# A graph attention block: scores with nodes as output rows, low products last, layer products around the extra count, the last output tile in two widths

**Profile.** The page is one execution under the profiler, slowest core; times in us unless marked ns, Lnnn a source line. Parts: engine busy times, 40 slices in busy tenths (PEclk is TensorE's granted clock), DMA queues, the critical chain, the costliest instruction groups (busy, mean ns, idle before and its releaser), DMA issues. The chain is left out here.

```text
span 990.3 us, 14405 instructions
## 1 busy us (share of the span) xinstructions
PE 959.0 (97%) x5560; PEld 890.0 (90%) x5560; DVE 760.1 (77%) x1062; ACT 365.5 (37%) x524; POOL 22.0 (2%) x34
## 2 busy tenths in 40 slices
PE   6899999999999999999999999999999999999996
PEld 3667764999999999999999999999999869999996
DVE  5999998799999749997998998988878183233232
ACT  1344433112222134555555465465464461001000
POOL 1000000000000000001001000010010000000000
PEclk9999999999999999999999999999999999999999
DMA  6124172254344381216317136138632173223201
GB/s 184 22 51 148 33 244 82 95 162 154 99 158 129 113 232 65 80 51 130 90 39 163 56 88 120 52 90 280 197 93 72 47 187 122 108 79 110 76 32 32
DMA packets 60889, 108.10 MB, mean 109 GB/s; under 512 B 17212, under 2 KB 44445, under 8 KB 59686
## 3 DMA queue, kind: packets, MB, share of 16 engines
q1 hardware_dynamic: 42884, 66.34, 22.2%
q0 software_dynamic: 4048, 18.60, 7.9%
q10 hardware_dynamic: 13906, 22.47, 7.1%
HBM read 80.31 MB, written 27.08 MB: 108 GB/s over the span
## 5 line engine op out<-in xcount | busy, mean ns | idle before, releaser
L1239 PE MATMUL ps<-R_W 125*125 125x193 f32 x2400 | 397.8, 327 | 5.0 <-ACT R_XIN L678 3.9
L1239 PEld LDWEIGHTS ps<-R_W 125*125 125x125 f32 x2400 | 391.3, 188 | 8.7 <-ACT R_XIN L678 7.6
L663 ACT ACTIVATE R_W<-R_EXP,s 125x1250 f32<-125x1250 f32 x120 | 161.2, 1344 | 162.8 <-PE ps L1239 98.3
L944 DVE SCALAR_TENSOR_TENSOR R_W<-R_W,R_CNT 125x1250 f32<-125x1250 f32 x120 | 174.5, 1454 | 3.9 <-DVE R_EXP L933 2.0
L903 DVE CUSTOM_DVE_ANT_0 R_ROWS<-R_MASK,R_ROWS 125x1250 bf16<-125x1250 bf16 x100 | 138.6, 1455 | 4.5 <-ACTq L616 4.5
L1161 PE MATMUL ps<-Wl_hi,x_hi 128*125 128x384 f32 x360 | 122.7, 341 | 0.0
L1161 PE MATMUL ps<-Wl_hi,x_lo 128*125 128x384 f32 x360 | 122.2, 340 | 0.0
L1161 PE MATMUL ps<-Wl_lo,x_hi 128*125 128x384 f32 x360 | 122.2, 340 | 0.0
L1310 PE MATMUL ps<-Wo_hi,xs_hi 128*125 128x384 f32 x324 | 109.5, 338 | 0.3 <-PE ps L1288 0.3
L1310 PE MATMUL ps<-Wo_lo,xs_hi 128*125 128x384 f32 x324 | 109.2, 337 | 0.0
L1310 PE MATMUL ps<-Wo_hi,xs_lo 128*125 128x384 f32 x324 | 109.2, 337 | 0.0
(11 more groups left out here) (143 smaller groups left out, 798.4 us busy)
## 6 DMA issues: line engine op xcount, KB each, us to landing
xs_dram<-R_XIN POOLq DMA_DIRECT2D x18, 625.0 KB, 10.2
h_dram<-R_HOUT ACTq DMA_DIRECT2D x30, 336.0 KB
R_W<-h_dram SPq DMA_DIRECT2D x12, 840.0 KB
R_ROWS<-as_dram SPq DMA_DIRECT2D x12, 625.0 KB, 4.1
R_EXP<-u_dram SPq DMA_DIRECT2D x6, 1250.0 KB, 6.4
R_X<-u_dram SPq DMA_DIRECT2D x6, 1250.0 KB, 5.6
R_ROWS<-in_W_all SPq DMA_DIRECT2D x18, 384.0 KB, 3.3
Wo_sb<-in_W_out POOLq DMA_DIRECT2D x1, 6912.0 KB, 27.8
```

The lines of the kernel that those rows point to most:

```text
L663: nc.scalar.activation(prob[r % PSLOTS], expo[:, r % XSLOTS], ACT.Exp, bias=s02[:, r % NT, ds(2 * p + r // NT, 1)]).then_inc(S["exp_done"], 1)
L944: nc.vector.scalar_tensor_tensor(out=prob[r % PSLOTS], in0=prob[r % PSLOTS], scalar=HUGE, in1=cntT[:, r % NT], op0=ALU.min, op1=ALU.mult). ...
L1239: ins = mm(ps[0:PT, o:o + HW], prob[r % PSLOTS][:, t * PT:(t + 1) * PT], hB[:, q, j], start=(j == 0 and t % 2 == 0), stop=(j == NT - 1), s ...
```

**Timings so far.**

| | before |
|---|---|
| median of 3 runs (lowest to highest) | 992.59 us (992.36 to 992.59) |
| profiled execution: its own time | 991.97 us |
| its span | 990.3 us |
| TensorE products busy | 959.0 us (97%) |
| TensorE weight loads busy | 890.0 us (90%) |
| VectorE busy | 760.1 us (77%) |
| ScalarE busy | 365.5 us (37%) |
| granted TensorE clock, mean | 0.995 |

**Reference program.**

```python
x1 = relu(x @ W_ah + b_ah)
def gat_conv(x, src, dst, W, a_src, a_dst, b):
    h = (x @ W).reshape(N, H, C)
    as_n = (h * a_src).sum(-1)
    ad_n = (h * a_dst).sum(-1)
    e = leaky_relu(as_n[src] + ad_n[dst], 0.2)
    m = segment_max(e, dst)
    p = exp(e - m[dst])
    s = segment_sum(p, dst)
    alpha = p / (s[dst] + 1e-16)
    return segment_sum(alpha[:, :, None] * h[src], dst).reshape(N, H * C) + b
xs = [relu(gat_conv(x1, src, dst, W, a_s, a_d, b)) for W, a_s, a_d, b in three layers]
y = relu(concatenate(xs, axis=1) @ W_out + b_out)
out = layernorm(x + y)      # per node, over 768 features
```

**Change tried.**

- The scores of a block are ten products, one for each tile of nodes, with x1 as the weights and V's 24 columns streaming, in place of three with V as the weights and up to 500 nodes streaming. VectorE copies them from PSUM as rows of nodes, and TensorE's transposes, now the other way round, make the 24 rows for DRAM, which ScalarE copies out.
- In the first layer tile, the products with the low half of x1 come after all others.
- Before the extra count TensorE makes three blocks of the layer products of tile 1, and after its matrix product the next two blocks and four blocks of tile 2. Before, five blocks of tile 1 came after it.
- In all output tiles the 768 columns are split 512 + 256 instead of 384 + 384. In the last tile all of the first width is made before the second, and VectorE's bias, relu, residual and statistics go width by width.

```diff
--- before.py
+++ after.py
@@ -41,6 +41,7 @@
 X1_ORDER = [(m, 0) for m in range(KT)] + [(m, g) for m in range(KT) for g in (1, 2)]
 X1_STEPS = KT * len(X1_ORDER)
 HALF = D // 2
+WIDTHS = ((0, BANK), (BANK, D))
 HW = C + 1
 PAIRS = LH // 2
 DEFER = LH - 2
@@ -267,7 +268,7 @@
         names = """edges_in small_in consts_made edges_f reach_sb reachT_ps ab_sb rows_ps table_sb
             turn_ps turn_sb ones_ready win_done acc_free stage_sb mask_mm mask_ready
             more_in more_chain more_read more_ones more_ps more_stage more_mm more_mask
-            v_made x1_lo asad_ps asadT_ps asadT_sb as_stored
+            v_made x1_lo asad_ps asad_sb asadT_ps asadT_sb as_stored
             max_made scores_ready b_pair_sb uT_ps uT_sb u_stored
             late_moved w_in w_hi w_lo h_ps h_sb x_ready exp_done p_ready p_used hB_ones
             rsum_sb rinv_sb out_evac attT_ps attT_sb xs_stored xs_free u_used wo_in
@@ -596,10 +597,14 @@
                     act.wait_ge(S["win_done"], NW)
                     round_w(0)
             act.wait_ge(S["v_made"], 2 * HEADS * KT * LAYERS)
-            act.wait_ge(S["asad_ps"], KT)
-            for g, (t0, w) in enumerate(GROUPS):
-                nc.scalar.copy(asadT[:, t0 * PT:(t0 + w) * PT], bank(2 + g)[0:2 * LH, 0:w * PT]).then_inc(S["asadT_sb"], 1)
             round_w(1)
+
+            def scores_out():
+
+                act.wait_ge(S["asadT_ps"], 1)
+                for g, (t0, w) in enumerate(GROUPS):
+                    nc.scalar.copy(asadT[:, t0 * PT:(t0 + w) * PT], bank(5 + g)[0:2 * LH, 0:w * PT]
+                                   ).then_inc(S["asadT_sb"], 1)
 
             act.sem_inc(S["exp_done"], XSLOTS)
 
@@ -647,6 +652,7 @@
                     if t == ROUND_AT and 1 <= n < PARTS - 1:
                         round_w(n + 1)
                     if n == 0 and t == 0:
+                        scores_out()
                         more_masks()
                     if n == PARTS - 1 and t - EXP_AT in (0, 1):
                         exp_tile(0, t - EXP_AT)
@@ -883,10 +889,11 @@
                 dve.wait_ge(S["asad_ps"], m + 1)
                 nc.vector.tensor_tensor(x1_lo[:, m], x1T[:, m], x1_hi[:, m].bitcast(f32), ALU.subtract
                                         ).then_inc(S["x1_lo"], 1)
+            nc.vector.tensor_copy(asad[:], bank(4)[0:PT, 0:NT * 2 * LH].rearrange("p (t h) -> p t h", t=NT)
+                                  ).then_inc(S["asad_sb"], 1)
             more_counts()
 
-            dve.wait_ge(S["asadT_ps"], 1)
-            link(nc.vector.tensor_copy(asad[:], bank(7)[0:PT, 0:NT * 2 * LH].rearrange("p (t h) -> p t h", t=NT)))
+            dve.wait_ge(S["asad_sb"], 1)
             nc.vector.tensor_scalar(s08[:], asad[:, :, 0:LH], 1.0 - SLOPE, None, ALU.mult)
             link(nc.vector.tensor_scalar(s02[:], asad[:, :, 0:LH], SLOPE, None, ALU.mult))
             dve.sem_inc(S["scores_ready"], 1)
@@ -1036,18 +1043,20 @@
                 i = t % 2
                 if 2 <= t + 1 < NT:
                     rest_xs(t + 1)
-                dve.wait_ge(S["y_ps"], t + 1)
-                y_ps = ps[0:PT, (1 - i) * 2 * BANK:(2 - i) * 2 * BANK].rearrange("p (c f) -> p c f", c=2)[:, :, 0:HALF]
-                ins = nc.vector.tensor_tensor(yt[:, i].rearrange("p (c f) -> p c f", c=2), y_ps,
-                                              boB.rearrange("p (c f) -> p c f", c=2), ALU.add)
-                ins.then_inc(S["y_sum"], 1)
-                dve.wait_ge(S["y_sum"], t + 1)
+                y_ps = ps[0:PT, (1 - i) * 2 * BANK:(1 - i) * 2 * BANK + D]
                 dve.wait_ge(res_in[i], 16 * (t // 2 + 1))
-                nc.vector.scalar_tensor_tensor(out=yt[:, i], in0=yt[:, i], scalar=0.0, in1=xres[:, i],
-                                               op0=ALU.max, op1=ALU.add).then_inc(S["res_used"], 1)
-                dve.wait_ge(S["res_used"], t + 1)
-                for c in range(2):
-                    ins = nc.vector.bn_stats(stats[:, c], yt[:, i, c * HALF:(c + 1) * HALF])
+                for part, (f0, f1) in enumerate(WIDTHS if t == NT - 1 else ((0, D),)):
+                    dve.wait_ge(S["y_ps"], t + 1 + part)
+                    nc.vector.tensor_tensor(yt[:, i, f0:f1], y_ps[:, f0:f1], boB[:, f0:f1], ALU.add).then_inc(S["y_sum"], 1)
+                    dve.wait_ge(S["y_sum"], t + 1 + part)
+                    nc.vector.scalar_tensor_tensor(out=yt[:, i, f0:f1], in0=yt[:, i, f0:f1], scalar=0.0,
+                                                   in1=xres[:, i, f0:f1], op0=ALU.max, op1=ALU.add).then_inc(S["res_used"], 1)
+                    dve.wait_ge(S["res_used"], t + 1 + part)
+                    if t == NT - 1:
+                        ins = nc.vector.bn_stats(stats[:, part], yt[:, i, part * HALF:(part + 1) * HALF])
+                if t < NT - 1:
+                    for c in range(2):
+                        ins = nc.vector.bn_stats(stats[:, c], yt[:, i, c * HALF:(c + 1) * HALF])
                 link(ins)
                 nc.vector.bn_aggr(mv[:, i], stats[:].rearrange("p c s -> p (c s)")).then_inc(S["stat_done"], 1)
                 dve.wait_ge(S["std_done"], t + 1)
@@ -1138,9 +1147,9 @@
             def scores(k):
 
                 pe.wait_ge(S["turn_sb"], x1_whole(k))
-                for g, (t0, w) in enumerate(GROUPS):
-                    ins = mm(ps[0:2 * LH, (2 + g) * BANK:(2 + g) * BANK + w * PT], V[:, k], x1T[:, k, t0 * PT:(t0 + w) * PT],
-                             start=(k == 0), stop=(k == KT - 1))
+                for t in range(NT):
+                    ins = mm(bank(4)[0:PT, t * 2 * LH:(t + 1) * 2 * LH], x1T[:, k, t * PT:(t + 1) * PT], V[:, k],
+                             start=(k == 0 and t == 0), stop=(k == KT - 1), skip_group_check=True)
                 ins.then_inc(S["asad_ps"], 1)
 
             for s in range(half_way, X1_STEPS):
@@ -1154,33 +1163,46 @@
 
                 place = bank((2 * (n % 2) + t) % 4)[0:PT, 0:HALF]
                 for k in blocks:
-                    if n == 0 and t == 0:
-                        pe.wait_ge(S["x1_lo"], k + 1)
-                        pe.wait_ge(S["w_lo"], 1)
                     for i, (xx, ww) in enumerate(((x1_hi, Wl_hi), (x1_hi, Wl_lo), (x1_lo, Wl_hi))):
                         ins = mm(place, xx[:, k, t * PT:(t + 1) * PT], ww[n][:, k],
                                  start=(k == 0 and i == 0), stop=(k == blocks[-1] and i == 2), skip_group_check=True)
                 return ins
 
+            def h_first():
+
+                place = bank(0)[0:PT, 0:HALF]
+                pe.wait_ge(S["w_lo"], 1)
+                for k in range(KT):
+                    for ww in (Wl_hi, Wl_lo):
+                        mm(place, x1_hi[:, k, 0:PT], ww[0][:, k], start=(k == 0 and ww is Wl_hi), stop=False)
+                for k in range(KT):
+                    pe.wait_ge(S["x1_lo"], k + 1)
+                    ins = mm(place, x1_lo[:, k, 0:PT], Wl_hi[0][:, k], start=False, stop=(k == KT - 1))
+                return ins
+
             def scores_turn():
 
-                pe.wait_ge(S["asadT_sb"], len(GROUPS))
-                for t in range(NT):
-                    ins = nc.tensor.transpose(bank(7)[0:PT, t * 2 * LH:(t + 1) * 2 * LH], asadT[:, t * PT:(t + 1) * PT],
-                                              ident[0:2 * LH, 0:2 * LH])
+                pe.wait_ge(S["asad_sb"], 1)
+                for g, (t0, w) in enumerate(GROUPS):
+                    for t in range(w):
+                        ins = nc.tensor.transpose(bank(5 + g)[0:2 * LH, t * PT:(t + 1) * PT], asad[:, t0 + t],
+                                                  ident[0:PT, 0:PT])
                 ins.then_inc(S["asadT_ps"], 1)
 
             def more_counts():
 
                 pe.sem_inc(S["more_mm"], 1)
                 more, each = passes(pe)
-                pe.wait_ge(S["h_sb"], 2)
+                pe.wait_ge(S["h_sb"], 3)
                 with pe.Fori(0, more) as t:
                     with pe.Fori(0, each) as w:
                         nth = t * NW + w
+                        h_products(0, 1, range(KT // 2))
+                        pe.wait_ge(S["asadT_sb"], len(GROUPS))
                         pe.wait_ge(S["more_ones"], nth + 1)
                         edge_products(bank(7)[0:PT, 256:256 + MC], ones_more, True, True).then_inc(S["more_ps"], 1)
-                        h_products(0, 1, range(KT - 1))
+                        h_products(0, 1, range(KT // 2, KT - 1))
+                        h_products(0, 2, range(KT - 2))
                         pe.wait_ge(S["more_stage"], nth + 1)
                         pe.wait_ge(S["more_mask"], 2 * nth + 1)
                         mask_block(stage_more, 4, S["more_mm"])
@@ -1197,8 +1219,8 @@
                     pe.wait_ge(S["w_lo"], n + 1)
                 for t in range(NT):
                     pe.wait_ge(S["h_sb"], NT * n + t + 1)
-                    first = KT - 1 if n == 0 and t == 1 else 0
```

(48 more changed lines are left out.)

**Outcome.** The edit cost 0.62% of the run time.

The changed kernel takes 998.21 us (median of 4 runs, 997.72 to 999.26) where the kernel before takes 992.48 us beside it (4 runs, 992.08 to 992.59): a ratio of 1.0062, 95% interval 1.0047 to 1.0076, so it is slower by 0.6%, about 6 us. The profiled execution has a span of 996.3 us, 6.0 more than before, and a mean granted clock of 0.988.

What follows compares the result with a forecast made beforehand. The prediction took TensorE as the bound, held by loading the next weights: 992.6 + 20.2 (widths) + 7.1 (scores) - 2.7 (extra count) - 1.6 (end) = 1015.6 us. Range 987 to 1019 us; slower 0.59.

Steps and rivals of the forecast that it cites:

- Widths: Output tiles: the 256-column product stays at its load's 174 ns, so a 512+256 pair takes 390 for 349 ns; +20.2 us.
- Scores: Scores stage: 120 records at 0.166 us, each a load and a 24-column stream, take 19.9 us for 12.77; +7.1 us.
- the strongest other way: Weight loads hide at 0.116 us spacing: new output widths cost nothing, scores stage +1.1, total 989.4 us; faster given chance 0.33.
- Extra count: Before the extra count: layer products fill TensorE's 1.11 us idle gap, and the lowered clock's 1.6 us goes too; -2.7 us.
- End: After the last product: with 512 columns done ahead, VectorE's two passes and statistics save 0.53 + 0.53 + 0.5; -1.6 us.

**Why the prediction missed.**

The main cause of the slower time: TensorE's granted clock halved during the new scores. They stream 24 columns after each load of 125 weight columns, and 4.2 us into the stage the clock went from 1.00 to 0.50 and stayed there for about 20 us, with the engine never idle. With the old scores put back alone, the changed kernel took 987.32 us, 0.4% under the kernel before instead of 0.6% over it; with the new scores left in and only their streams widened from 24 to 96 columns it took 987.95 us. So of the 1.0% that the scores cost, all but 0.04% (0.9966 - 0.9962, within the intervals) went with the clock.

Step by step:

- **Widths, forecast +20 us, measured nothing.** The failed step. I took the 174 ns between 384-column products for the time of the next weight load, and so held the 256-column product at 174 ns. The trace of the changed kernel has 0.233 us for 512 columns, 0.118 for 256, and the one before 0.175 for 384 (means of the output stage): 0.45 to 0.46 ns a column at every width, so the spacing goes with the columns. From the first float32r product of the output stage to the end of the last, 170.77 us passed after the change and 170.71 before (819.40 to 990.17, 811.85 to 982.56). With the output part alone on the kernel before the ratio was 0.9990, where this step asks for 1.02. That 174 is more than 384/2.4 = 160 was a true reading; that the excess is the load was a guess, and I had no row with a narrower product of this kind to test it. (The 20.2 of the sum is also a little more than its own 486 x 41 ns = 19.9 us.)
- **Scores, forecast +7.1 us, measured +8.6 and 1.6 more behind them.** Near in size by luck, wrong in mechanism. I priced 120 records at a load floor of 0.166 us and full clock. At full clock they stood 0.109 us apart, with 24 columns as with 96: the spacing is a third lower, and with 96 columns the stage took 13.31 us, 0.5 us longer than the old one's 12.77. The other 8 us came from records 0.210 us apart at the low clock. The Trainium skill (TensorE: Matmul & The Clock Gate, section LDWEIGHTS) states that a load takes its columns over 1.2 in ns, by which 125 columns are an estimated 104 ns. The 0.109 us at full clock fit that, the 0.210 us at the low clock do not, and the measurement decides. The 0.16 us came from the attention's plain f32 products, whose spacing is that of their stream: the old scores' products of 500 columns stood 0.419 us apart, 0.84 ns a column, and 193 columns at that rate are 0.162 us. So that row is explained by its stream and shows no load floor. The second floor that I had read in the trace, 0.116 us for the f32 transposes, was nearly the right one, and I had given it to the strongest other way (below).
- **The clock, not forecast.** I read the granted clock as something that falls after idle time, since the only fall in that part of the old trace came behind a 1.11 us wait. In the changed kernel it fell with PE busy throughout. The Trainium skill (TensorE: Matmul & The Clock Gate, section HAM oscillation) also tells of the low clock through idle gaps of TensorE; these runs show it without one, and the measurement decides.
- **Extra count, forecast -2.7 us, borne out for the wait alone.** The wait of 1.1 us is gone. The 1.6 us of clock were not a price of that wait: the kernel with the new widths alone has the same wait (1.09 us) and a clock of 1.00 behind it, where the trace before has 0.51 for 3.4 us. The kernel with everything but the new scores and the one with the new widths alone stand at 0.9962 and 0.9990, 2.8 us apart, but six of the second one's ten executions had a lower mean clock (0.995 to 0.997). Its four at 0.999 have a median of 988.6 us, 1.3 us above the 987.3 of the first, whose eight were all at 0.998 or 0.999. So the new order is worth about 1.3 us where the clock stays up, and more in executions in which it would have fallen. What decides between the two sorts of execution is open. In the changed kernel the ten layer products behind the scores gave 1.6 us of it back.
- **End, forecast -1.6 us, the trace shows -1.5.** VectorE's two passes take 0.42 us instead of 0.96, the statistics 0.56 instead of 1.02.

The strongest other way in the prediction, loads that hide at a shorter spacing, did hold for both widths and loads. It would have given 989.4 us, and the run with 96 columns, in which loads bind and the clock stays, came out at 987.95. What stood between that and the 998.21 us is the clock.

Left open: which of the smaller streams' properties the clock follows, and why wide products between the narrow ones did not help (that kernel took 1.0102 of the time before, the clock at 0.50 for 27 us). It is shown only that wider streams of the scores themselves, spread over two PSUM banks, kept it up.

**What to carry to other kernels.**

Before turning a matmul round so that the large operand becomes the weights, multiply the number of loads by their spacing (here 0.109 us for 125 f32 columns at full clock and 0.210 at the low one, two loads for one plain f32 product), and ask what the clock will do: a stage of many loads and short streams can halve it though PE shows 100% busy, and the wide work behind it pays too. Look at the granted clock of every stage that a change makes narrower. A spacing above columns over 2.4 GHz is not proof of a load floor: compare two widths of the same kind of product before building on it. And look whether a low clock in the trace comes back in other executions before counting it as a gain.

**What the runs showed of the hardware.**

- The clock halved with TensorE busy in every slice: 0.50 from about 160.3 to 180.8 us, under the 24-column streams and the first wide products behind them, and 1.00 under 96-column streams with the same loads (13.31 us for the stage against 21.48). Useless columns made the kernel 1% faster.
- Loads of 125 f32 weight columns with short streams stood 0.109 us apart at full clock, with 24 streamed columns as with 96, and 0.210 us at half clock.
- The same wait of 1.1 us was followed by a low clock in one trace (0.51 for 3.4 us) and by none in another.
- Sprinkling in wide products did not hold the clock: 0.50 for 27 us with two 384-column products after every ten narrow records.
- Float32r products cost 0.45 to 0.46 ns a column at 256, 384 and 512 columns (0.118, 0.175, 0.233 us) at full clock, above the 0.417 of one column a cycle; at the low clock 384 columns take 0.32 us, exactly one a cycle. The Trainium skill (TensorE: Matmul & The Clock Gate, section Back-to-back issue gap) has columns over 2.4 plus 2.5 ns for a single product at full clock, about 216 ns for 512; the 233 ns measured for this kind of product are more.
